# A decoder layer with routed experts: token list built per batch in the cross stage, and expert matrices split in row blocks there and behind it

## The edit

- The token list is a 128 x 128 matrix `list_t` that stays in SBUF. Each batch, once its logits are there, gets two new steps in `cross_plan`: "rank" (two products with `before` and `ones`, then a DVE chain that gives every pair a slot in its expert's region of 2048) and "list" (marks by comparison, on POOL for batches 0 to 2 and on DVE for batch 3; eight products; the sum is added to `list_t`).
- `experts` then only computes the tiles' experts and shifts, picks the rows of `list_t` by one product, and gathers.
- Of the 16 matrix pieces, 14 are loaded and split high (ACT) inside `cross`, 12 of them also low there (POOL); POOL does the low part of two, and SyncE, ACT and DVE all of the last two, in `experts`.
- All buffers of `cross` have fixed places; `on_sb` has one buffer and not two, `a_hi`/`a_lo` one and not two, `x_sb` three and not two; the loads of attention outputs and the stores of normed rows move to other steps.

Cut to its core:

```diff
+S_AT = ((167, 183), (125, 141), (48, 0), (109, 77))
+RAW_AT = (40, 44, 64, 68)
+EARLY = 3 * PIECES + 2
+class Matrices:
...
+    def load(self, sp, s_dram, n):
+        same = [m for m in range(n) if self.slot(m) == self.slot(n)]
+        if same:
+            sp.wait_ge(self.lo_done, same[-1] + 1)
+        sp.dma_start(self.raw[self.slot(n)][:], self.rows(s_dram, n)).then_inc(self.loaded[self.slot(n)], 16)
+    def high(self, act, n):
+        same = [m for m in range(n + 1) if self.slot(m) == self.slot(n)]
+        act.wait_ge(self.loaded[self.slot(n)], 16 * len(same))
+        act.activation(self.piece(self.hi, n), self.source(n), ACT.Copy).then_inc(self.hi_done, 1)
+    def low(self, eng, n, done):
+        eng.wait_ge(self.hi_done, n + 1)
+        eng.tensor_tensor(self.piece(self.lo, n), self.source(n), self.piece(self.hi, n).bitcast(F32), ALU.subtract).then_inc(done, 1)
...
     plan = energies(0) + turned("o_t", 0) + turned("a_t", 0) + energies(1) + rows("o_proj", 0)
+    for b in range(B - 1):
+        plan += turned("x1_t", b) + turned("o_t", b + 1)
+        plan += [("rank", b - 1)] if b else []
+        plan += rows("mix", b) + ([("list", b - 1)] if b else []) + turned("a_t", b + 1) + rows("o_proj", b + 1)
         plan += turned("x2_t", b) + [("logit", b)] + energies(b + 2)
+        plan += [("logit_t", b)] if b + 2 < B else []
+    b = B - 1
+    mix = rows("mix", b)
+    plan += turned("x1_t", b) + [("logit_t", b - 1), mix[0], ("rank", b - 1)] + mix[1:] + [("list", b - 1)]
+    plan += turned("x2_t", b) + [("logit", b), ("logit_t", b), ("rank", b), ("list", b)]
...
+    loads_at = {("a_t", 0, 0): (0, 1), ("x1_t", 0, 0): (2, 3), ("mix", 1, 0): (4, 5), ("o_proj", last, 0): (6, 7), ("mix", last, 0): (8, 9),
+                ("logit", last): (10, 11), ("rank", last): (12, 13)}
+    highs_at = {("o_proj", 0, 0): (0, 1), ("mix", 0, 0): (2, 3), ("o_proj", last, 0): (4, 5), ("mix", last, 0): (6, 7), ("mix", last, 2): (8, 9),
+                ("logit", last): (10, 11), ("rank", last): (12, 13)}
+    lows_at = {("o_proj", 0, 0): (0, 1), ("mix", 0, 0): (2, 3), ("o_proj", last, 0): (4, 5), ("mix", last, 0): (6,), ("x2_t", last, 0): (7, 8, 9),
+               ("logit", last): (10, 11)}
+    marks_at = {("mix", 1, 0): 0, ("mix", 2, 0): 1, ("mix", last, 2): 2}
...
+        def mark(eng, b, m):
+            for i in range(TILES):
+                eng.tensor_scalar(marks[b][0][m][:, i], g.i128[:], lane[:, b, m, i:i + 1], None, ALU.is_equal)
+                ins = eng.tensor_scalar(marks[b][1][m][:, i], g.i128[:], tile_of[:, b, m, i:i + 1], g.token[:, TILES * b + i:TILES * b + i + 1],
+                                        ALU.is_equal, ALU.mult)
+            ins.then_inc(marked, 1)
...
         @block.vector
...
+            dve.wait_ge(routing_done, 12)
...
+                if kind == "rank":
+                    own = slice(TILES * b, TILES * (b + 1))
+                    dve.wait_ge(full[bank], nth + 1)
+                    link(dve.tensor_copy(tot[:], ps[bank][:, P:P + TILES * E].rearrange("p (i e) -> p e i", e=E)))
...
+                    dve.tensor_copy(tile_of[:, b], tile_i[:]).then_inc(ranked, 1)
+                    if b == last:
+                        dve.wait_ge(ranked, B)
+                        for m in range(2):
+                            mark(dve, b, m)
+                if kind == "list":
...
+                    dve.wait_ge(full[bank], nth + 1)
+                    if b:
+                        dve.wait_ge(listed, b)
+                        dve.tensor_tensor(g.list_t[:], ps[bank][:, 0:P], g.list_t[:], ALU.add).then_inc(listed, 1)
...
 def experts(...):
         @block.sync
-            for n in range(PIECES * KC):
-                if n >= RAW:
-                    wait_low_s(sp, n - RAW)
...
+            for n in range(EARLY, PIECES * KC):
+                s.load(sp, s_dram, n)
...
         @block.gpsimd
-            for n in POOL_PIECES:
-                low_s(pool, n, s_lo_pool)
-            pool.wait_ge(tokens_ready, 1)
+            for piece in range(EARLY - 2, EARLY):
+                s.low(pool, piece, s.lo_done)
+            pool.wait_ge(rows_ready, 2)
+            pool.wait_ge(g.x_stored, 16 * B)
...
         @block.vector
-            for u in range(2 * TT // LIST):
...
+            link(dve.tensor_tensor(row[:], row[:], g.tile_128[:], ALU.add))
+            dve.tensor_scalar(own_row[:], row[:], g.lane_128[:], None, ALU.is_equal).then_inc(rows_ready, 1)
+            dve.wait_ge(tokens_full, 1)
+            dve.tensor_copy(row_i[:], PS_Y[0][:, 0:J]).then_inc(rows_ready, 1)
+            for piece in range(EARLY, PIECES * KC):
+                s.low(dve, piece, s.lo_last)
...
         @block.tensor
-            for u in range(2 * TT // LIST):
...
+            pe.wait_ge(rows_ready, 1)
+            pe.matmul(PS_Y[0][:, 0:J], g.list_t[:], own_row[:], start=True, stop=True).then_inc(tokens_full, 1)
+            pe.wait_ge(rows_ready, 2)
             turn(0)
-            wait_low_s(pe, PIECES * KC - 1)
+            pe.wait_ge(s.lo_done, EARLY)
+            pe.wait_ge(s.lo_last, PIECES * KC - EARLY)
```

More of the change, by code:

```diff
@@ L36 @@
 J = 2 * TOK // P + E - 1
+REGION = TOK
 PIECES = 4
@@ L86, in __init__, with slot, rows, piece @@
         self.wx_in, self.c_in, self.wo_in, self.id_done = sem("wx_in"), sem("c_in"), sem("wo_in"), sem("id_done")
-        self.x_in = [sem(f"x_in{i}") for i in range(2)]
-        self.on_in = [sem(f"on_in{i}") for i in range(2)]
+        self.x_in = [sem(f"x_in{i}") for i in range(3)]
+        self.on_in = sem("on_in")
+S_AT = ((167, 183), (125, 141), (48, 0), (109, 77))
+RAW_AT = (40, 44, 64, 68)
+EARLY = 3 * PIECES + 2
+class Matrices:
+    def __init__(self, nc, ctx, arena):
+        sem = lambda name: ctx.enter_context(nc.semaphore(name))
+        self.hi = [arena.at(f"s_hi{k}", [P, E, D], F32R, hi * KB) for k, (hi, lo) in enumerate(S_AT)]
+        self.lo = [arena.at(f"s_lo{k}", [P, E, D], F32R, lo * KB) for k, (hi, lo) in enumerate(S_AT)]
+        self.raw = [arena.at(f"s_raw{i}", [P, ROWS_S * E], F32, at * KB) for i, at in enumerate(RAW_AT)]
+        self.loaded = [sem(f"s_in{i}") for i in range(len(RAW_AT))]
+        self.hi_done, self.lo_done, self.lo_last = sem("s_hi_done"), sem("s_lo_done"), sem("s_lo_last")
+    def slot(self, n):
+        return n % (2 if n < PIECES else 4)
+    def rows(self, s_dram, n):
+        of_k = s_dram[(n // PIECES) * P * D:(n // PIECES + 1) * P * D]
+        return of_k.rearrange("(p q r) e -> p q (r e)", p=P, q=PIECES)[:, n % PIECES]
+    def piece(self, part, n):
+        return part[n // PIECES][:, :, n % PIECES * ROWS_S:(n % PIECES + 1) * ROWS_S]
+    def source(self, n):
+        return self.raw[self.slot(n)][:].rearrange("p (r e) -> p e r", e=E)
+    def load(self, sp, s_dram, n):
[10 more added lines that the diff above has]
+        eng.tensor_tensor(self.piece(self.lo, n), self.source(n), self.piece(self.hi, n).bitcast(F32), ALU.subtract).then_inc(done, 1)
 class Common:
@@ L784, in cross @@
         var_e, rstd, m_half = sb("var_e", [P, 2, TILES], F32), sb("rstd", [P, 2, TILES], F32), sb("m_half", [P, TILES], F32)
-        lg_sb = sb("lg_sb", [P, T], F32)
+        keep, tot = sb("keep", [P, E, TILES], F32), sb("tot", [P, E, TILES], F32)
+        run, past = sb("run", [P, E, TILES], F32), sb("past_c", [P, E, TILES], F32)
+        rank, prod = sb("rank", [P, TILES, E], F32), sb("prod", [P, TILES, E], F32)
+        lane_i, tile_i = sb("lane_i", [P, 2, TILES], I32), sb("tile_i", [P, 2, TILES], I32)
+        lane, tile_of = sb("lane", [P, B, 2, TILES], F32), sb("tile_of", [P, B, 2, TILES], F32)
+        marks = [[arena.at(f"{name}{b}_{m}", [P, TILES, P], F32R, at * KB) for m, at in enumerate(ats)]
+                 for b in range(2) for name, ats in (("lane_mark", ((199, 203), (93, 97))[b]), ("tile_mark", ((201, 157), (95, 99))[b]))]
+        marks = [marks[0:2] if b < last else marks[2:4] for b in range(B)]
         ps = [ctx.enter_context(nc.psum_tensor(f"ps_c{i}", [P, T], F32)) for i in range(8)]
@@ L825, in _ @@
                     sp.dma_start(c_raw[:], ctx_t[b + 1].rearrange("(k p) t -> p k t", p=P)).then_inc(c_in, 16)
-                if kind == "mix" and step[2] == TILES - 1:
+                if kind == "o_proj" and step[2] == 0 and b + 1 < B:
+                    sp.wait_ge(t_lo_done, KC * (turn_no[("o_t", b)] + 1))
+                    load_outputs(sp, ahead, o_dram, b + 1)
+                if kind == "x2_t" and step[2] == KC - 1:
                     sp.wait_ge(norm_done, TILES * (norm_no[("mix", b)] + 1))
[L829 to L838, removed]
+                    sp.dma_start(x2_dram[b * T:(b + 1) * T].rearrange("(i p) f -> p i f", p=P), x_sb[b % 3][:]).then_inc(g.x_stored, 16)
+                if step == ("mix", 1, 0):
+                    sp.wait_ge(g.x_stored, 16)
+                    xb, xn = bank_of[("x2_t", 0, KC - 1)]
+                    sp.wait_ge(full[xb], xn + 1)
```

(140 more changed lines are left out.)

243 lines of the change are left out of this document (102 added, 141 removed).

## The program it belongs to

```python
x = layernorm(x + attn(x, Wq, Wk, Wv, Wo))      # 32 heads, window of 128
x = layernorm(x + cross(x, ctx_1024))           # maps of 512 x 512 from ctx, applied to x's features
x = layernorm(x + ffn(x))

def ffn(x):
    xt = x.reshape(-1, H)                        # 2048 x 512
    logits = jnp.clip(xt @ gate_w.T, -50.0, 50.0)
    top_w, top_idx = jax.lax.top_k(logits, 2)
    rw = jax.nn.softmax(top_w, axis=-1)
    deltas = jax.nn.softmax(expert_atom_weights, axis=-1) @ atoms
    weighted = deltas * jax.nn.sigmoid(importance)
    rows, cols = mask_idx // H, mask_idx % H
    vals = jnp.einsum('tk,tks->ts', rw, weighted[top_idx])
    contrib = jax.ops.segment_sum((xt[:, cols] * vals).T, rows, num_segments=H)
    return xt @ W.T + contrib.T
```

## The kernel as it stood

| | |
|---|---|
| median of 3 runs | 906.76 us (902.12 to 906.92) |
| profiled execution: time / span | 908.95 us / 907.2 us |
| PE busy | 701.4 us, 77% |
| DVE busy | 547.5 us, 60% |
| ACT busy | 337.9 us, 37% |
| POOL busy | 188.9 us, 21% |
| granted TensorE clock, mean | 0.889 |

### One profiled run, no edit

The page is one execution under the profiler, slowest core; times in us unless marked ns, Lnnn a source line. Parts: engine busy times, 40 slices in busy tenths (PEclk is TensorE's granted clock), DMA queues, the critical chain, the costliest instruction groups (busy, mean ns, idle before and its releaser), DMA issues. The chain is left out here.

```text
span 907.2 us, 14129 instructions
## 1 busy us (share of the span) xinstructions
PE 701.4 (77%) x4773; PEld 530.7 (58%) x4773; DVE 547.5 (60%) x1829; ACT 337.9 (37%) x590; POOL 188.9 (21%) x185
## 2 busy tenths in 40 slices
PE   4669999989999999998758789899502599999200
PEld 3546676667666667664447677777402488888100
DVE  5467766775656765676067789796479522222364
ACT  4115444443334443355643234232165333333022
POOL 2000210020023222332130020100022322221484
PEclk9899999999989998999988899999755699999655
DMA  6876868577766667669131050201155355554476
GB/s 226 165 141 151 207 163 215 139 178 181 168 176 140 123 138 138 115 117 271 38 116 47 1 162 1 93 1 47 55 177 161 117 162 163 163 163 128 143 242 205
DMA packets 65480, 125.58 MB, mean 138 GB/s; under 512 B 14531, under 2 KB 29635, under 8 KB 62339
## 3 DMA queue, kind: packets, MB, share of 16 engines
q1 hardware_dynamic: 52819, 105.54, 42.9%
q0 software_dynamic: 10288, 18.75, 9.0%
q10 hardware_dynamic: 2304, 0.40, 0.3%
HBM read 75.93 MB, written 48.23 MB: 137 GB/s over the span
## 5 line engine op out<-in xcount | busy, mean ns | idle before, releaser
L546 DVE CUSTOM_DVE_ANT_0 masked<-ps_s,mask 128x256 bf16<-128x256 f32 (+1 forms) x512 | 172.9, 385 | 112.7 <-PE ps_s L657 112.5
L482 ACT ACTIVATE probs<-ps_e 128x512 f32<-128x512 f32 (+1 forms) x256 | 126.2, 542 | 142.5 <-PE ps_e L683 124.0
L676 PE MATMUL ps_e<-q_st,k_st 99*128 99x256 bf16 (+1 forms) x512 | 95.5, 269 | 13.7 <-DMA q_st<-m_part 8.3
L657 PE MATMUL ps_s<-k_st,q_st 96*128 96x256 bf16 (+1 forms) x512 | 89.9, 273 | 13.3 <-DMA q_st<-parts_dram 9.6
L1356 DVE TENSOR_TENSOR l_lo<-ps_x,l_hi 128x512 fp32r<-128x512 f32 x39 | 27.0, 692 | 99.1 <-ACT l_hi L1257 99.1
L417 POOL DMA_INDIRECT s_dram<-e_value,e_index x32 | 50.2, 1568 | 129.8 <-DMA s_dram<-e_value,e_index 121.4
L676 PEld LDWEIGHTS ps_e<-q_st,k_st 99*128 99x128 bf16 x512 | 47.0, 101 | 45.7 <-ACT probs L482 13.5
L657 PEld LDWEIGHTS ps_s<-k_st,q_st 96*128 96x128 bf16 x512 | 33.9, 101 | 41.3 <-issue 16.6
L1222 POOL DMA_INDIRECT xg<-x_dram,pair_token x39 | 38.8, 995 | 90.8 <-PE ps_x L1408 76.6
L719 PE MATMUL ps_o<-probs,v_sb 128*17 128x256 f32 (+1 forms) x1024 | 56.9, 364 | 0.8 <-ACT probs L482 0.8
L1245 ACT ACTIVATE s_raw<-ps_x 128x512 f32<-128x512 f32 x39 | 23.3, 597 | 85.2 <-PE ps_x L1423 85.2
(11 more groups left out here) (229 smaller groups left out, 1452.4 us busy)
## 6 DMA issues: line engine op xcount, KB each, us to landing
parts_dram<-parts SPq DMA_DIRECT2D x32, 384.0 KB, 2.6
y_dram<-s_raw SPq DMA_DIRECT2D x39, 256.0 KB, 2.0
s_dram<-x_raw SPq DMA_DIRECT2D x16, 512.0 KB, 4.6
o_dram<-o_sb SPq DMA_DIRECT2D x32, 256.0 KB, 4.6
s_raw<-s_dram SPq DMA_DIRECT2D x16, 512.0 KB, 3.9
k_st<-parts_dram SPq DMA_DIRECT2D x16, 384.0 KB, 6.3
q_st<-parts_dram SPq DMA_DIRECT2D x16, 384.0 KB, 7.8
x_raw<-in_x_t SPq DMA_DIRECT2D x4, 1024.0 KB, 12.2
```

Source lines behind the costliest of these rows:

```text
L482: act.activation(probs[:, head % SLOTS, c0:c1], ps_e[e % 2][:, 0:c1 - c0], ACT.Exp).then_inc(exp_done, 1)
L546: last = dve.tensor_tensor_reduce(out=masked[:, s % 2, n * width:(n + 1) * width], in0=ps_s[s % 3][:, n * width:(n + 1) * width], in1=mask ...
L657: mm = pe.matmul(ps[:, n * width:(n + 1) * width], q_st[0:ROWS, r % STACKS, h, i * P:(i + 1) * P], k_st[0:ROWS, r % STACKS, h, (i + 1) * P ...
L676: mm = pe.matmul(ps_e[e % 2][:, c0:c0 + width], k_st[0:MROWS, r % STACKS, h, j * P:(j + 1) * P], q_st[0:MROWS, r % STACKS, h, j * P:j * P ...
```

## A guess before measuring

The prediction took DVE's serial chain of subtractions and list before the first expert product to lie on the path to the end: 33 us less there, 12 more in the nearly full cross stage, 21 off, giving 886 us, range 872 to 900.

## Timing with the edit

Change in run time: +2.6%.

The changed kernel takes 926.35 us (median of 4 runs, 923.85 to 932.88) against 904.46 us (902.12 to 906.92) of the kernel before, a ratio of 1.0258 with a 95% interval of 1.0212 to 1.0303: slower by about 22 us. POOL is busy for 252.6 us instead of 188.9; PE (716.5), DVE (547.1) and ACT (338.9) hardly differ in sum.

The account below looks back on a forecast made before the run.

Parts of the forecast that it names:

- the gap: Stretch between the cross stage and the first expert product, 62 us before the change, claimed to lie on the path.
- The gap becomes about 29 us: 33 us less.: Between cross stage and first expert product: the serial DVE chain of subtractions and list leaves; 62 us shrinks by 33.
- 22 us for steps, products and the gather: Left before the first expert product: 12 us DVE steps, 3 short products, block's end and waits, 7 gather and turning.
- 6 for holds: Before the first expert product: POOL's four last subtractions stretch DVE operations, 6 us added of a possible 10.
- I take half of the 25 us or so as real: 12 us longer: Cross stage: ranking, its products, POOL subtractions and marks cost about 25 us, half taken as real, 12 us longer.
- POOL subtractions and the marks hold DVE now and then.: Cross stage: ten POOL subtractions and the marks occasionally hold DVE, counted within the 25 us or so.
- The other side that the prediction named: Cross stage: holds 25 us, ranking and products 18, marks delaying the norm; 45 us growth, 918 us; slower given 0.07.

## Afterwards

### Why the prediction was wrong

The main cause of the 22 us is that POOL made the other engines wait, in two ways that cost nearly the same. POOL made 16 marks for a batch in 10.9 us at a place where PE and DVE stood behind them in order; with the same marks on POOL moved behind the norm's rstd (the scale of each row, which POOL computes and DVE applies), and the list product moved behind the gate logits, the kernel took 904.8 us and not 926.4. And POOL's subtractions of matrix pieces held DVE, three quarters of it in the cross stage and the rest in the gap behind it; with zeros filled in for eight of them, which leaves out their low parts, and nothing reordered, it took 905.9 us. With both edits it took 887.4 us, 17 us faster than the kernel before.

That this is near the forecast of 886 is in part luck: the run leaves out work that the kernel needs, and still has a wait of 6.5 us for POOL; the two errors of the gap, told next, nearly cancel in it.

Point by point:

- "The gap becomes about 29 us: 33 us less." The mechanism held: the long serial chain left the path. The size was 8 us off: from the last logits to the first expert product it was 63 us, and it became 37. The forecast had 22 us for steps, products and the gather, and 6 for holds, 28 told as about 29. Measured, two of POOL's pairs of subtractions held `hot` (the comparison that marks a token's experts) for 5.1 us and `region` with `held` (the first two steps behind the stage) for 5.3, 10.4 in all, and the rest took 26.5. With zeros in place of those subtractions, and the marks reordered, the gap was 28.4 us (12.8 in the cross stage, 15.6 behind it), which looks like the forecast and has other parts.
- "I take half of the 25 us or so as real: 12 us longer", for the cross stage. This is the step that failed; of the 40 us between forecast and measurement some 31 lie here. Up to the last logits the stage grew by 43 us. The sum had priced the new work by its busy time, halved for overlap. The ranking and its products did come out near that: with both edits the stage grew by 15 us up to the last logits, about 5 of them one wait for POOL that was left. The rest was no busy time. PE stood 18.0 us waiting for POOL's marks, DVE 19.0 us for rstd where it had waited 3.0 (much of the two at the same time), and POOL's subtractions held DVE for 10 us. The transposes behind the first two waits for marks ran at a granted clock of 0.50 and 0.56, 3.63 and 3.35 us for 16 and not 1.91 at 1.00; behind the last norm they took 3.65 us before the change too.
- "POOL subtractions and the marks hold DVE now and then." They were counted as one small thing. The first four subtractions cost nothing: the second norm of batch 0 comes 68.1 us into the stage, and 68.6 before. The next two met additions from PSUM and statistics, which kept their 0.7 us. The late ones fell on `hot` in the last two batches (2.6 and 5.1 us more), on the last norm (9.49 us and not 1.92), and on the two steps behind the stage. It was not their number that mattered, but whether a DVE operation of the kind that can be held was due on the path at that moment.
- The other side that the prediction named, all holds and all added work in full and marks that delay the norm, at 918 us, came nearest in time, and being slower at all was given 7 chances in 100. Its parts were others: of its 45 us it gave 25 to the holds and 2 to the marks, while moving the marks gave 21.6 us back and taking out eight subtractions 20.4. The plan of steps, with the list product between mix and the next transposes and the marks ahead of rstd, was in the diff; reading each engine's order around the new steps would have shown the wait. POOL's rate in the row at hand, 2.86 us for 1024 numbers, gives an estimate of 5.7 us for 16 marks of 128 numbers, too little, but no longer nothing.
- Which engine made the marks was the smaller question. Made by DVE, they still left the kernel at 912.5 us, because DVE is nearly full in this stage: 3.7 us of marks and about 4.3 us of rank chain lengthened a batch by 7.

### What to carry to other kernels

Price work that goes into a running stage by what stands behind it in each engine's order, not by its busy time: 11 us on an engine that is 20% busy cost more than 4 us on one that is full. Put a slow producer behind the short results that others need from its engine, and its consumer as late in the plan as its buffers allow. And when POOL is given work beside a DVE chain, check which DVE operations of the chain are of the kinds that were held here (`tensor_scalar` and casts from SBUF to SBUF, operations on two SBUF tensors), and keep POOL's long operations away from them in time, or spread them so that they never stand in a row.

### What the runs showed of the hardware

A POOL operation on SBUF held some DVE operations completely and others not at all. While POOL subtracted for 6.13 us from 498.95 us on in the changed kernel, DVE's additions from PSUM and its statistics kept their 0.7 us. Norms (one source and result in SBUF), a cast of 8 numbers and a comparison of two SBUF tensors stood until POOL had done. The Trainium skill, SBUF — State Buffer, section "SBUF: two separate sides", says that DVE and GpSimd share a pair of SBUF ports as an exclusive lock for a whole instruction, and that it is taken by DVE operations in a two-port mode, and by those with two SBUF inputs only against a GpSimd operation that reads SBUF; the kinds held here agree. The fills, which read nothing, agree too: with zeros filled in and nothing reordered, `held`, which has two SBUF inputs, took its 0.17 us beside a fill of 0.97 us, while `region` and `tiles_f`, with one SBUF input, took 0.93 and 0.68 us and not 0.2.

Mostly one DVE operation stood for one POOL operation. The last norm is four operations: the first three took 3.06 us each, beside one subtraction each, and the fourth 0.53; the two of `hot` took 2.73 and 2.77 us. But it also went further than one: of five subtractions in a row, 2.8 us each, a single cast of 8 numbers bore 10.91 us, and the first operation of a norm stood 2.93 us beside three fills of 0.95 us. What decides between the two cases the runs do not show.
